# The second product of a sparse feed-forward as seven block products of 256 columns, issued in pairs between other steps

**Profiler page.** One profiled execution on the slowest core, in us unless ns is written; L12 is line 12 of the kernel. 1 busy time (PEld: TensorE's weight loads), 2 busy tenths in 40 slices (PEclk: granted clock), 3 DMA queues, 4 the chain that ended last, 5 costly groups with the idle time before them and its releaser, 6 DMA issues. The chain is left out here.

```text
span 3770.4 us, 38854 instructions
## 1 busy us (share of the span) xinstructions
PE 3667.1 (97%) x14520; PEld 2008.3 (53%) x14520; DVE 1941.6 (51%) x3205; ACT 955.1 (25%) x1950; POOL 931.3 (25%) x844
## 2 busy tenths in 40 slices
PE   7999999999999999999999999999999999999998
PEld 5665555555555555544444566566656654444443
DVE  5775223222322322244444667555553357999995
ACT  3443222222222222211111255423222222000000
POOL 4554333333333333400000255311110010000000
PEclk9999999999999999999999999999999999999999
DMA  4001000000000000010000100010000000111111
GB/s 178 29 1 40 1 29 1 29 0 29 1 29 28 1 28 1 13 36 12 12 23 12 49 7 6 1 50 13 31 27 1 6 6 17 34 34 34 34 28 45
DMA packets 83574, 89.75 MB, mean 24 GB/s; under 512 B 28320, under 2 KB 59424, under 8 KB 82752
## 3 DMA queue, kind: packets, MB, share of 16 engines
q1 hardware_dynamic: 83392, 87.28, 7.6%
HBM read 83.07 MB, written 4.19 MB: 23 GB/s over the span
## 5 line engine op out<-in xcount | busy, mean ns | idle before, releaser
L1357 PE MATMUL pp<-HT,W 128*128 128x512 f32 (+2 forms) x3904 | 1327.3, 493 | 30.7 <-DMA HT<-x_T 14.0
L1357 PEld LDWEIGHTS pp<-HT,W 128*128 128x128 f32 (+1 forms) x3904 | 630.9, 190 | 626.0 <-issue 607.5
L1357 PE MATMUL ou<-W,OT 128*128 128x512 f32 x1920 | 852.2, 595 | 10.5 <-DVE X L1272 9.7
L1357 PEld LDWEIGHTS ou<-W,OT 128*128 128x128 f32 x1920 | 355.0, 190 | 436.9 <-issue 399.9
L1272 DVE TENSOR_TENSOR X<-X,ou 128x512 f32<-128x512 f32 x448 | 303.9, 682 | 441.6 <-PE ou L1357 441.5
L905 POOL TENSOR_TENSOR E<-E,small 128x512 f32<-128x512 f32 x256 | 264.6, 1055 | 1049.4 <-DVE small L1255 1049.4
L877 POOL TENSOR_TENSOR SW<-SW,AUX 128x512 f32<-128x512 f32 x160 | 203.7, 1273 | 549.8 <-ACT SW L936 549.7
L935 ACT ACTIVATE SW<-pp 64x512 f32<-64x512 f32 x224 | 123.0, 549 | 763.2 <-PE pp L1357 762.4
L1194 DVE TENSOR_TENSOR QT<-pp,AUX 128x512 f32<-128x512 f32 x128 | 88.5, 692 | 423.7 <-ACT SW L936 423.7
L1357 PEld LDWEIGHTS pp<-W,HT 128*128 128x128 f32 x2304 | 267.4, 192 | 17.0 <-issue 15.8
L1357 PE MATMUL pp<-W,HT 128*128 128x128 f32 (+1 forms) x2304 | 269.8, 275 | 0.0
(11 more groups left out here) (105 smaller groups left out, 3517.2 us busy)
## 6 DMA issues: line engine op xcount, KB each, us to landing
W<-cross_q SPq DMA_DIRECT2D x8, 1024.0 KB, 5.5
W<-cross_o SPq DMA_DIRECT2D x8, 1024.0 KB, 8.5
HT<-x_T SPq DMA_DIRECT2D x4, 1024.0 KB, 11.7
X<-x_tok SPq DMA_DIRECT2D x4, 1024.0 KB, 14.9
HT<-ctx_T SPq DMA_DIRECT2D x4, 1024.0 KB, 15.8
HT<-ctx_T SPq DMA_DIRECT2D x16, 256.0 KB, 4.9
out<-X SPq DMA_DIRECT2D x4, 1024.0 KB, 4.3
W<-w1T SPq DMA_DIRECT2D x7, 512.0 KB, 3.8
```

What stands on the lines that cost most here:

```text
L1357: ins = pe.matmul(ps, lhsT, rhs, start=i == 0, stop=i == len(pairs) - 1)
```

**Timings so far.**

| what | before |
|---|---|
| median of 3 runs | 3771.81 us (3770.97 to 3772.89) |
| the profiled execution: own time, span | 3772.26 us, 3770.4 us |
| busy share of the span: PE, PEld, DVE, ACT, POOL | 97%, 53%, 51%, 25%, 25% |
| mean granted clock of TensorE | 0.996 of full speed |
| F4's matmuls (`ou<-W,PT`) | 198.7 us busy, 448 instructions |

**Task.**

```python
def _L0_ffn_ref(x, c1_w, c2_w, w1, w2t):
    ...
    inter = xf @ c1_w.T @ c2_w.T
    n_blocks = INTER // SPARSITY
    blk = inter.reshape(B * T, n_blocks, SPARSITY)
    idx = jnp.argmax(blk, axis=-1) + jnp.arange(0, INTER, SPARSITY)
    w1_g = w1[idx]
    w2_g = w2t[idx]
    h = jax.nn.relu(jnp.einsum('bkm,bm->bk', w1_g, xf))
    out = jnp.einsum('bk,bkm->bm', h, w2_g)
    return out.reshape(B, T, M)
...
    x = _layernorm(x + _L0_ffn_ref(x, L0_ffn_c1_w, L0_ffn_c2_w, L0_ffn_w1, L0_ffn_w2t), axis=-1)
```

**Modification.**

`hsel` is seen as 2 x 2 blocks of 128 inner rows x 256 tokens, and `w2` as 2 x 2 blocks of 128 inner rows x 256 columns. Seven products of such blocks (each two matmuls of 256 columns, one for each tile of 128 tokens) take the place of eight matmuls of 512 columns. GpSimd forms the four sums of `w2`'s blocks once a set, and the four sums of `hsel`'s blocks once a task, both in buffers of their own. Three of the products are accumulated in PSUM onto one that VectorE has read. VectorE adds seven results of 128 x 2 x 256 a task: five into quarters of `X`, two into a running sum for the group, `cross_sum`, which it adds to three quarters of `X` before the norm's statistics. `hsel` is doubled. F1 is split: its first half stays, the low-rank scores and its second half become FZ. F4 becomes four parts of two, two, two and one products, placed after F1, after FZ, after F2 and after F3; for the last task, the two projections of the next stage come after its first and second parts.

```diff
--- before.py
+++ after.py
@@ -343,7 +343,7 @@
         self.low_rank(0)
         self.low_rank(1)
         self.output(c[-1], list(range(TILES)))
-        self.feed_forward_0(tasks[2], lambda: [self.quarter(tasks[3][0], i) for i in range(2)])
+        self.feed_forward_0(tasks[2], lambda i: self.quarter(tasks[3][0], i))
 
         c = tasks[4]
         self.last_cross = c[-1].wset
@@ -400,24 +403,39 @@
             task.f3.sc = self.use("sc", ("dve",), 2)
             self.finish_norm()
 
-        def f4(task):
-            task.f4 = self.add("F4", task=task)
-            task.f4.ou = self.use("ou", ("dve",), TILES)
+        def f4(task, part):
+            s = self.add("F4", task=task, part=part)
+            s.ou = self.use("ou", ("dve",), 1 if part == 3 else 2)
+            task.d += s.ou
             self.set_done[task.wset] = self.count("ou")
 
         f1(tasks[0])
+        fz(tasks[0])
         for i, task in enumerate(tasks):
-            if i + 1 < len(tasks):
-                f1(tasks[i + 1])
+            following = tasks[i + 1] if i + 1 < len(tasks) else None
+            done = tasks[i - 1] if i else None
+            if following:
+                f1(following)
+            if done:
+                f4(done, 0)
+            if following:
+                fz(following)
+            if done:
+                f4(done, 1)
             f2(task)
-            if i:
-                f4(tasks[i - 1])
+            if done:
+                f4(done, 2)
             f3(task)
-            if i:
-                self.after(tasks[i - 1])
+            if done:
+                f4(done, 3)
+                self.after(done)
             self.turn_norms(1)
-        before_last()
-        f4(tasks[-1])
+        f4(tasks[-1], 0)
+        before_last(0)
+        f4(tasks[-1], 1)
+        before_last(1)
+        f4(tasks[-1], 2)
+        f4(tasks[-1], 3)
...
-        hsel = PTf[:, 0:1024].rearrange("p (c n) -> p c n", c=2)
+        hsel = PTf.rearrange("p (r c n) -> p r c n", r=2, c=2)
+        hsel_sums = SUMf[:, 0:2048].rearrange("p (r k n) -> p r k n", r=2, k=4)
+        cross_sum = AUX[:, 2048:4096].rearrange("p (g n) -> p g n", g=GROUPS)
...
+
+        def w2_sums(wset):
+
+            return wslot(wset)[:, 2048:3072].rearrange("p (k n) -> p k n", k=4)
...
-                if (st.kind == "F4" or st.kind == "D" and TILES - 1 in st.tiles) and st.task.group == GROUPS - 1:
+                if (st.kind == "F4" and st.part == 3 or st.kind == "D" and TILES - 1 in st.tiles) and (
+                        st.task.group == GROUPS - 1):
                     done = st.task.wset
...
+                if st.kind == "F1" and st.task.group == 0:
+                    task = st.task
+                    w2 = ffn_weights(wslot(task.wset))[1]
+                    b11, b12, b21, b22 = (w2[:, c, h:h + 256] for c in range(2) for h in (0, 256))
+                    t = w2_sums(task.wset)
+                    pool.wait_ge(s_w[task.wset % 2], loaded[task.wset])
+                    pool.tensor_tensor(t[:, 0, :], b12, b11, ALU.subtract).then_inc(s_wsum, 1)
+                    pool.tensor_tensor(t[:, 2, :], b22, b12, ALU.subtract).then_inc(s_wsum, 1)
+                    pool.wait_ge(s_wsum, 4 * task.sub + 1)
+                    pool.tensor_tensor(t[:, 1, :], b22, t[:, 0, :], ALU.subtract).then_inc(s_wsum, 1)
+                    pool.wait_ge(s_wsum, 4 * task.sub + 3)
+                    pool.tensor_tensor(t[:, 3, :], b21, t[:, 1, :], ALU.subtract).then_inc(s_wsum, 1)
+                if st.kind == "F3":
+                    task = st.task
+                    a11, a21, a12, a22 = (hsel[:, task.n % 2, c, h:h + 256] for c in range(2) for h in (0, 256))
+                    t = hsel_sums[:, task.n % 2]
+                    pool.wait_ge(by_dve["sc"], st.sc[0].dve)
+                    if task.n >= 2:
+                        pool.wait_ge(full["ou"], ffn_tasks[task.n - 2].d[-1].n + 1)
+                    pool.tensor_tensor(t[:, 2, :], a11, a21, ALU.subtract).then_inc(s_hsum, 1)
+                    pool.wait_ge(by_dve["sc"], st.sc[1].dve)
+                    pool.tensor_tensor(t[:, 0, :], a21, a22, ALU.add).then_inc(s_hsum, 1)
+                    pool.wait_ge(s_hsum, 4 * task.n + 2)
+                    pool.tensor_tensor(t[:, 1, :], t[:, 0, :], a11, ALU.subtract).then_inc(s_hsum, 1)
+                    pool.wait_ge(s_hsum, 4 * task.n + 3)
+                    pool.tensor_tensor(t[:, 3, :], a12, t[:, 1, :], ALU.subtract).then_inc(s_hsum, 1)
                 if st.kind == "LS":
...
@@ -1258,7 +1314,28 @@
                     head(1)
                     tail(0)
                     tail(1)
-                if st.kind in ("D", "F4", "G2"):
+                if st.kind == "F4":
+                    task = st.task
+                    at = task.group * TILES
+                    lower, upper = X[:, at:at + 2, :], X[:, at + 2:at + 4, :]
+                    held = cross_sum[:, task.group, :].rearrange("p (i n) -> p i n", i=2)
+                    if st.part == 0:
+                        dve.wait_ge(by_dve["ou"], st.ou[0].dve - 1)
+                    if task.first and st.part == 0:
+                        dve.wait_ge(s_xn, TILES * GROUPS * task.stage - TILES * (GROUPS - 1))
+                    parts = (held, held, lower[:, :, 0:256], upper[:, :, 256:512], upper[:, :, 256:512],
+                             upper[:, :, 0:256], lower[:, :, 256:512])
+                    for k, u in enumerate(st.ou, 2 * st.part):
+                        dst = parts[k]
+                        dve.wait_ge(full["ou"], u.n + 1)
+                        if k in (1, 4):
+                            dve.wait_ge(by_dve["ou"], u.dve - 1)
+                        src = blocked(bank("ou", u)[:, :], 2)
+                        if k == 0 and task.sub == 0:
+                            dve.tensor_copy(dst, src).then_inc(by_dve["ou"], 1)
+                        else:
+                            dve.tensor_tensor(dst, dst, src, ALU.add).then_inc(by_dve["ou"], 1)
+                if st.kind in ("D", "G2"):
                     task = st.task
                     if task.stage == 0:
                         dve.wait_ge(s_x, 16 * GROUPS)
...
@@ -1279,6 +1356,13 @@
                     dve.wait_ge(by_dve["ou"], st.added)
                     if st.n:
                         dve.wait_ge(s_xn, TILES * st.n)
+                    if st.stage == 2:
+                        at = st.group * TILES
+                        held = cross_sum[:, st.group, :].rearrange("p (i n) -> p i n", i=2)
+                        for t, h in ((0, 256), (2, 0), (2, 256)):
+                            dst = X[:, at + t:at + t + 2, h:h + 256]
+                            dve.tensor_tensor(dst, dst, held, ALU.add).then_inc(s_xsum, 1)
+                        dve.wait_ge(s_xsum, 3 * (st.group + 1))
                     for i in range(TILES):
...
@@ -1308,17 +1392,17 @@
                                           ALU.is_ge).then_inc(by_dve["sc"], 1)
                     if task.n >= 2:
                         dve.wait_ge(by_dve["sc"], ffn_tasks[task.n - 2].f3.sc[1].dve)
...
+                    if task.n >= 2:
+                        dve.wait_ge(full["ou"], ffn_tasks[task.n - 2].d[-1].n + 1)
                     for c, u in enumerate(st.sc):
                         dve.wait_ge(full["sc"], u.n + 1)
-                        dve.scalar_tensor_tensor(out=hsel[:, c, :], in0=bank("sc", u)[:, :], scalar=-TIE,
+                        dve.scalar_tensor_tensor(out=hsel[:, task.n % 2, c, :], in0=bank("sc", u)[:, :], scalar=-TIE,
                                                  in1=relu[:, task.n % 2, c, :], op0=ALU.is_equal,
                                                  op1=ALU.mult).then_inc(by_dve["sc"], 1)
                 if st.kind == "G1":
...
@@ -1507,22 +1591,24 @@
                     ps = take("pp", st.pp[0])
                     product(ps[0:RANK, :], [(c1_sb[:, c, :], x_cols(2, c, st.group))
                                             for c in range(KC)]).then_inc(full["pp"], 1)
-                if st.kind == "F1":
+                if st.kind in ("F1", "FZ"):
                     task = st.task
                     sub = task.sub
                     w1, _ = ffn_weights(wslot(task.wset))
+
+                    def first_products(c):
+                        pe.wait_ge(s_w[task.wset % 2], loaded[task.wset])
+                        ps = take("pp", task.f1.pp[c])
+                        product(ps[:, :], [(w1[:, k, c * P:(c + 1) * P], x_cols(2, k, task.group))
+                                           for k in range(KC)]).then_inc(full["pp"], 1)
+
+                    if st.kind == "F1":
+                        first_products(0)
+                        continue
                     if sub == 0:
                         z = next(s for s in steps if s.kind == "Z" and s.group == task.group)
                         read(pe, "pp", z.pp[0])
-
-                    def first_products(c):
```

(46 more changed lines are left out.)

**Estimate beforehand.** TensorE was taken to bound the stage: 18 us saved by fewer columns, less about 3 us of bare chain and 2 us of other waits, left 13 us and a forecast of 3759 us, between 3747 and 3772.

**After the run.** New time over old: 0.9973, so close to no change.

The changed kernel takes 3760.49 us (median of 9 runs, 3758.72 to 3762.05); beside it the kernel before took 3770.97 us (9 runs, 3767.12 to 3772.89). The ratio is 0.9973, 95% interval 0.9962 to 0.9983: faster by 10.5 us, 0.27%. The profiled execution has a span of 3757.0 us (3770.4 before) at a mean granted clock of 0.994 (0.996 before).

The account below looks back on a forecast made before the run.

Parts of the forecast that it names:

- 18 us saved: F4 on TensorE: 28 instructions of 256 columns a task, 6.44 us instead of 7.10, over 28 tasks.
- 5 given back: New waits of TensorE: about 3 us behind the last task and 2 us allowed elsewhere.
- The rate of a narrow matmul: F4's 256-column matmuls on TensorE: estimated at 0.23 us each, between half of 0.444 us and the 0.237 us of existing ones.
- The chain of selections and sums: After F3, two DVE selections, then three dependent POOL sums: ends some 4 us later, should just hide behind TensorE's work.
- bare once, behind the last task: The one place where TensorE would wait openly for the selections and sums, for about 3 us.
- waits elsewhere: Allowance of another 2 us for waits at places not named.
- The strongest way to the other side: POOL's sums take 1.3 us at any width: 1.5 us bare a task, 42 us lost, 3796 us; slower by over 0.2%: 0.09.

**Why the prediction was right, and where its terms were off.**

The prediction of 3759 us, 13 us below 3772, was borne out: 3760.5 us, 10.5 us below the kernel before. Its mechanism holds: fewer columns on TensorE, less what new waits give back. That the number is so near is luck: it expected 18 us saved and 5 given back; about 22 were saved and 16 given back, and 5 us came from a source that it did not count.

- **What makes it faster.** TensorE bounds the middle of the stage, and the change takes an eighth of the second product's columns from it. A task there went from 15.93 to 15.14 us. With the new order of the steps but the old eight matmuls a task took 15.93 us; so it is the columns. Against that kernel the body of the stage, up to the last task, fell from 426.6 to 406.9 us, 19.7 us for 25 second products; three more fall behind this cut.
- **The rate of a narrow matmul** was put at 0.23 us an instruction of 256 columns, just below the 0.237 us of busy time over count of other matmuls of that width, which made 18 us. The prediction took part of the 0.237 us for waiting; but the same quotient is 0.264 us for the new matmuls (206.8 us for 784), which start one after the other without a pause, so what it holds too much is overlap at the ends of short runs. The rate is 0.215 us, half of the 0.429 us of 512 columns. With the changes of shape between the pieces a task's period fell by 0.79 us, 22 us over 28 tasks. The weight loads of 0.19 us, 28 a task instead of 16, did not show.
- **The chain of selections and sums**, by which GpSimd's sums must end before the next second product starts, was said to be just hidden in mid-stage. It is, with nothing to spare: in the changed kernel the last sum, 0.72 us from 1896.79, ends at 1897.51, TensorE's weight load starts at 1897.59, and its matmul at 1897.66, the instant at which the engine is free. Without the sums a task took 15.11 us, 0.03 us less.
- **The step that failed** is what is given back: the chain "bare once, behind the last task, for about 3 us", and 2 us more for waits elsewhere. Against the kernel with the new order alone, the changed kernel is 10.1 us longer at the stage's end (55.8 against 45.7) and 3.8 us longer at the start of the next stage. That makes 13.9 us, and 16 with the 2.4 us that three cheaper second products should have saved at the stage's end. The runs and traces show four parts of it.
  - The chain was bare one task earlier than expected: the second product of the last task but one has no F1 of a following task ahead of it, and TensorE stood for 3.52 us. Behind the last task the norm's transposes cover most of the chain (1.27 us of idle time).
  - VectorE's queue had no term of its own in the sum, since that engine is half idle in mid-stage; behind those 3.52 us it is the later wait. The addition that frees an `ou` bank stood there behind normalisations, the `cross_sum` additions and the statistics of a finished group, and TensorE stood for another 3.59 us. In the next stage the last group's `cross_sum` additions stand ahead of a softmax and TensorE waits 4.30 us instead of 2.37.
  - The sums slow VectorE: four normalisations took 3.16 us beside them and 1.91 us without. So without the sums the products behind VectorE's queue started only 2.2 us earlier, though the wait of 3.52 us was gone, and 1.25 us of that came from the faster normalisations.
  - TensorE's clock fell to 0.50 behind the first of these waits. It fell again in the next stage, where forty matmuls took 6.33 us in the changed kernel and 4.70 us in every other run; why it fell there is open.

  Without the sums the kernel took 3753.3 us, without the `cross_sum` additions 3753.5 us, without both 3751.0 us: each alone gives back about 7 us, both together 9.5. By the traces 1.6 of the 2.9 us of overlap are that fall of the clock in the next stage, which both runs lack. With both left out, the stage's end was still 3.8 us longer than with the order alone (49.5 against 45.7); the cause of that rest stays open.
- **What the prediction did not count** is the order. Alone, with the old matmuls, it made the kernel 5.2 us faster (3765.99 against 3771.14 us). Half of that is two waits of 1.27 us for the low-rank result, which the split of F1 moves behind half a product; the other half lies at the stage's end. So about half of the 10.5 us is the order's; the 19.7 us won in the body, less the 13.9 us lost behind it, make the rest (5.8 us by the traces).
- **The strongest way to the other side**, sums of 1.3 us each whatever their width, did not come about: a sum of 256 columns takes 0.72 us. But the margin was thin. In the last rounds, while VectorE added `cross_sum` to `X`, two sums took 1.05 and 1.06 us, and there the chain showed: the next second product started 0.46 us late.

**What to carry to other kernels.**

Here the saving on the engine that bounds the loop was got in the loop's body, and the price of its new helpers was paid in the last rounds and the first steps of the next stage, where the work that hid them is missing. Read those rounds from the plan before you sum up, and look at what stands in an in-order queue ahead of the instruction that frees a buffer. An idle time need not be worth its length: with the wait of 3.52 us taken out, the products behind the next wait started only 2.2 us earlier. And a time that fits a theory is not yet its proof; the trace showed the rest. When a change reorders and replaces work at once, run the order alone: here it was half of the result.

**What the runs showed of the hardware.**

- GpSimd's sums and VectorE's work on SBUF slowed each other. While the sums ran, three `cross_sum` additions took 3.08 us instead of 1.90 and two sums 1.06 and 1.05 us instead of 0.72; four normalisations beside the sums took 3.16 us. With the sums left out, the same additions took 1.89 us and the normalisations 1.91, as in the kernel before. VectorE's additions from PSUM stayed at 0.68 to 0.69 us beside the sums.

```profile
2077.35 3.08 DVE L1364 TENSOR_TENSOR X<-X,AUX 128x512 f32<-128x512 f32 x3
```

```profile
2077.70 1.06 POOL L960 TENSOR_TENSOR SUM<-SUM,PT 128x256 f32<-128x256 f32 x1
```

  The Trainium skill, "SBUF — State Buffer", section "Who interferes with whom", states that a DVE instruction with two SBUF inputs contends with a GpSimd instruction that reads SBUF, and one with at most one such input, outside the 2-port modes, does not. By that rule the additions of `cross_sum` should collide with the sums and those of PSUM results should not; the trace agrees. The normalisations have one such input and were slowed all the same; whether they ran in a mode that the section excepts, no run here shows.

- At the stage's end TensorE's granted clock fell to 0.50, the lower of its two levels, after the engine had stood for 3.52 us and worked for about 1 us. Without the sums it fell there after pauses of 0.68 and 1.29 us. In the kernel before it stayed at 1.00 through pauses of 1.10 and 1.55 us at that place:

```profile
2119.03 3.70 PE L1357 MATMUL ou<-W,PT 128*128 128x512 f32 x8 [1.10 <-DVE PT L1321]
2124.28 3.70 PE L1357 MATMUL ou<-W,PT 128*128 128x512 f32 x8 [1.55 <-DVE X L1272]
```
